# Routing and norms inside the self-attention stage, and a loop of the cross-attention stage written out

**Profile.** The page is one execution under the profiler, slowest core; times in us unless marked ns, Lnnn a source line. Parts: engine busy times, 40 slices in busy tenths (PEclk is TensorE's granted clock), DMA queues, the critical chain, the costliest instruction groups (busy, mean ns, idle before and its releaser), DMA issues. The chain is left out here.

```text
span 3558.0 us, 94637 instructions
## 1 busy us (share of the span) xinstructions
PE 3208.0 (90%) x37447; PEld 2531.4 (71%) x37447; DVE 1983.9 (56%) x3752; ACT 1562.7 (44%) x3120; POOL 1203.3 (34%) x1010
## 2 busy tenths in 40 slices
PE   8669999999999994699997528999999999999996
PEld 6547777777777773577776517777888788787885
DVE  5135454545454546445545204777777777777775
ACT  3235454454454442343441114555555555555542
POOL 1012222222222221212112352555554554555543
PEclk9789999999999996899996559999999999999997
DMA  4551211212121215422212253444434444444531
GB/s 154 194 189 58 60 57 55 63 54 59 55 62 53 65 42 226 194 72 85 83 48 89 102 214 100 157 152 157 163 130 156 141 155 149 158 150 159 164 105 47
DMA packets 263252, 407.02 MB, mean 114 GB/s; under 512 B 85859, under 2 KB 151524, under 8 KB 248422
## 3 DMA queue, kind: packets, MB, share of 16 engines
q1 hardware_dynamic: 226982, 288.95, 25.3%
q10 hardware_dynamic: 18752, 63.25, 4.6%
q0 software_dynamic: 17280, 51.41, 3.9%
HBM read 288.48 MB, written 121.32 MB: 115 GB/s over the span
## 5 line engine op out<-in xcount | busy, mean ns | idle before, releaser
L1877 PE MATMUL e_bank_k<-e_xt,e_w 128*128 128x512 f32 x1824 | 498.4, 411 | 2.4 <-ACT e_kt L2148 2.4
L1797 POOL TENSOR_TENSOR e_w<-e_raw,e_w 128x1024 fp32r<-128x1024 f32 x152 | 366.6, 2436 | 156.5 <-ACT e_w L2117 156.1
L627 PE MATMUL c_bank_k<-c_cth,c_wk 128*128 128x512 f32 x1536 | 416.0, 412 | 0.8 <-DVE c_vend L920 0.8
L627 PE MATMUL c_bank_k<-c_wv,c_cth 128*128 128x512 f32 x1536 | 413.8, 410 | 0.0
L1877 PEld LDWEIGHTS e_bank_k<-e_xt,e_w 128*128 128x128 f32 x1824 | 324.8, 190 | 75.8 <-issue 9.4
L788 ACT ACTIVATE c_probs<-c_bank_s,c_negmax 128x257 f32<-128x257 f32 x512 | 237.1, 474 | 287.7 <-DVE c_negmax L874 240.3
L868 DVE COPY c_v<-c_bank_k 128x512 f32<-128x512 f32 x256 | 177.0, 691 | 292.5 <-PE c_bank_k L627 290.6
L627 PEld LDWEIGHTS c_bank_k<-c_cth,c_wk 128*128 128x128 f32 x1536 | 271.7, 190 | 82.7 <-issue 26.4
L627 PEld LDWEIGHTS c_bank_k<-c_wv,c_cth 128*128 128x128 f32 x1536 | 269.5, 188 | 80.2 <-issue 26.0
L2175 ACT ACTIVATE e_ex<-e_ex 128x512 f32<-128x512 f32 x304 | 189.9, 630 | 249.6 <-DVE e_ex L2352 248.9
L1877 PE MATMUL e_bank_k<-e_w,e_oth 128*128 128x512 f32 x912 | 244.5, 411 | 7.2 <-POOL e_oth L1824 7.2
(11 more groups left out here) (242 smaller groups left out, 5931.4 us busy)
## 6 DMA issues: line engine op xcount, KB each, us to landing
e_raw<-w SPq DMA_DIRECT2D x76, 1024.0 KB, 6.3
e_vw<-values_scratch SPq DMA_DIRECT2D x152, 256.0 KB, 4.0
c_ct<-ctx_t SPq DMA_DIRECT2D x128, 256.0 KB, 3.2
rows_scratch<-c_pad ACTq DMA_DIRECT2D x4, 5168.0 KB, 21.3
e_xr<-rows_scratch SPq DMA_DIRECT2D x19, 1024.0 KB, 5.4
values_scratch<-e_vs SPq DMA_DIRECT2D x76, 256.0 KB, 2.0
xn_scratch<-n_xt ACTq DMA_DIRECT2D x16, 1024.0 KB, 5.9
a_xn<-xn_scratch ACTq DMA_DIRECT2D x16, 1024.0 KB, 6.8
```

What stands on the lines that cost most here:

```text
L627: last = nc.tensor.matmul(bank_k[k][:], lhs, rhs, start=(c == 0 and q == 0), stop=(c == CC - 1 and q == 2))
L1797: nc.gpsimd.tensor_tensor(w[m][1][:, c], raw[RAW[m]][:, c], w[m][0][:, c].bitcast(F32), ALU.subtract).then_inc(s_w_split, 1)
L1877: last = nc.tensor.matmul(bank_k[bank][:], lhs, rhs, start=(c == 0 and q == 0), stop=(c == C - 1 and q == 2))
```

**Old kernel.**

| what | us |
|---|---|
| three runs, median | 3556.13 |
| the profiled execution: its own time | 3559.76 |
| the profiled execution: span | 3558.0 |
| cross-attention until its last store is issued | 1361.0 |
| second norm, first load to the next stage's first load | 1364.3 to 1441.4 |
| self-attention, to the first load of routing | 1441.4 to 1907.5 |
| routing, to the first load of the expert stage | 1907.5 to 2102.0 |
| experts | 2102.0 to 3558.0 |

**Reference program.**

```python
x = x + cross(_layernorm(x), ctx, ctx)          # 16 heads of 32, weights 512x512 and 256x512
qkv = _layernorm(x) @ w_qkv + b_qkv             # self-attention, 16 heads of 32, 32 keys per query
x = x + softmax(q @ k.T * SCALE) @ v @ w_proj + b_proj
h = _layernorm(x)
probs = softmax(h @ router_w + router_b)        # 4 experts
_, top2 = top_k(probs, 2)
for e in range(4):                              # tokens of the sequence that chose e, in order
    member = (top2 == e).any(-1)
    y = attention_e(h[member]) @ wo[e] + bo[e]
    x = x + where(member, probs[..., e], 0) * y
```

**Patch.** The second norm, the self-attention stage and the routing stage become one stage, `self_phase`, written out over its eight supertiles. It loads the rows of a supertile two ahead, norms them on POOL, transposes them on PE and splits them on ACT and DVE (`rows_hi`, `rows_lo`). It takes the statistics of each output tile from SBUF, norms it on POOL (`row`), and runs transposes, router product and choice of the supertile before (`m = s - 1`) between the products of this one. Its rows are written by 8 indirect DMAs a supertile (`scatter`). Since the counts of the experts are not known then, each expert gets a region of 4096 rows in the buffer and the pad fill grows with it from 9,792 to 17,984 rows. Scores are formed head by head from unpadded keys, in two halves, into two banks that one tile uses together and that the transposes share. In the cross-attention stage the loops over tiles are written out. The expert stage reads the first row of each run from a table.

```diff
+REGIONS = EXPERTS * TOK + (EXPERTS - 1) * N + 2 * HALO
...
-            with eng.Fori(1, TILES - 1) as i:
+            for i in range(1, TILES - 1):
...
-            with sp.Fori(1, TILES - 2) as i:
+            for i in range(1, TILES - 2):
...
-                lo = k * (COMP // 4)
-                for a, b in ((lo, lo + 2432), (lo + 2432, lo + COMP // 4)):
+                lo = k * (REGIONS // 4)
+                for a, b in ((lo, lo + 4480), (lo + 4480, lo + REGIONS // 4)):
                     rows = min(P, b - a)
                     act.dma_start(comp_d[a:b].rearrange("(k p) c -> p k c", p=rows),
...
+def self_phase(nc, scale, w_d, bias_d, bo_d, x_d, y_d, rw_d, rb_d, comp_d, tab_d, exp_d):
...
+            def normalise_rows(n, tiles):
+                if 0 in tiles:
+                    pool.wait_ge(s_mv, SUP * n + SUP)
+                    due(pool, s_norm_x, SUP * n)
+                    nc.gpsimd.tensor_scalar(rstd[:], mv[:, :, 1], EPS, 1.0, ALU.add, ALU.mult).then_inc(s_eps, 1)
+                    pool.wait_ge(s_eps, n + 1)
+                    nc.gpsimd.tensor_tensor(rstd[:], rstd[:], power[:], ALU.pow).then_inc(s_rstd, 1)
+                    pool.wait_ge(s_rstd, n + 1)
+                for t in tiles:
+                    nc.gpsimd.tensor_scalar(xi[:, t, :], xi[:, t, :], mv[:, t, 0:1], rstd[:, t:t + 1],
+                                            ALU.subtract, ALU.mult).then_inc(s_norm_x, 1)
...
+            def row(s, t):
+                i = SUP * s + t
+                b = t % 2
+                pool.wait_ge(s_y_mv, i + 1)
+                due(pool, s_row, i - 1)
+                nc.gpsimd.tensor_scalar(y_rstd[b][:], y_mv[b][:, 1:2], EPS, 1.0, ALU.add, ALU.mult)\
+                    .then_inc(s_y_eps, 1)
+                pool.wait_ge(s_y_eps, i + 1)
+                nc.gpsimd.tensor_tensor(y_rstd[b][:], y_rstd[b][:], power[:, 0:1], ALU.pow).then_inc(s_y_rstd, 1)
+                pool.wait_ge(s_y_rstd, i + 1)
+                nc.gpsimd.tensor_scalar(rows[s % 2][:, t, 0:D], y[b][:], y_mv[b][:, 0:1], y_rstd[b][:],
+                                        ALU.subtract, ALU.mult).then_inc(s_row, 1)
+            def scatter(s):
+                pool.wait_ge(s_place, 2 * s + 2)
+                pool.wait_ge(s_weight, s + 1)
+                pool.wait_ge(s_row, SUP * s + SUP)
+                pool.wait_ge(s_meta, 10 + 3 * s + 3)
+                for t in range(SUP):
+                    for k in range(2):
+                        nc.gpsimd.indirect_dma_start(comp_d, bass.IndirectOffsetOnAxis(ap=place[:, k, t:t + 1], axis=0),
+                                                     rows[s % 2][:, t, :], None).then_inc(s_put, 16)
...
+            for s in range(SUPERS):
+                more = s + 2 < SUPERS
+                normalise(s, 0)
+                if more:
+                    normalise_rows(s + 2, (0, 1))
+                normalise(s, 1)
+                if more:
+                    normalise_rows(s + 2, (2, 3))
+                number_rows(s)
+                normalise(s, 2)
+                output_lo(s, 0)
+                normalise(s, 3)
+                output_lo(s, 1)
+                output_lo(s, 2)
+                row(s, 0)
+                output_lo(s, 3)
+                row(s, 1)
+                row(s, 2)
+                if s:
+                    scatter(s - 1)
+                row(s, 3)
+            scatter(LAST)
+            pool.wait_ge(s_put, 16 * 2 * TILES)
...
+                for c in range(C):
+                    last = nc.tensor.transpose(bank_s[bank][:, c * P:(c + 1) * P], xi[:, t, c * P:(c + 1) * P], ident[:])
+                last.then_inc(s_spot[bank], 1)
...
+                for c in range(C):
+                    last = nc.tensor.matmul(bank_s[bank][:, t * EXPERTS:(t + 1) * EXPERTS], xt[t % 2][:, c, :],
+                                            rw[:, c, :], start=(c == 0), stop=(c == C - 1), skip_group_check=True)
+                last.then_inc(s_xt_used, 1)
...
+                    due(pe, s_shift, i)
+                    for odd in range(2):
+                        if odd:
+                            pe.wait_ge(s_scores_half, i + 1)
+                        for g in range(C):
+                            for q in range(TILE_SEQ):
+                                at = slice(t * P + LQ * q, t * P + LQ * q + LQ)
+                                for k in range(2):
+                                    r = 2 * odd + k
+                                    head = slice(DH * r, DH * r + DH)
+                                    col = odd * P + g * LQ
+                                    last = nc.tensor.matmul(bank_s[k][LQ * q:LQ * q + LQ, col:col + LQ],
+                                                            qt[head, g, at], kt[head, g, at],
+                                                            start=True, stop=True, skip_group_check=True)
+                        last.then_inc(s_scores if odd else s_scores_half, 1)
...
                 queries(0)
                 sums(0)
                 queries(1)
+                turn_routed(m, 0)
                 sums(1)
                 queries(2)
+                turn_routed(m, 1)
+                logits(m, 0)
                 project(0)
+                turn_routed(m, 2)
+                logits(m, 1)
                 sums(2)
                 queries(3)
+                turn_routed(m, 3)
+                logits(m, 2)
                 project(1)
+                turn_rows(s + 2, 0)
+                logits(m, 3)
                 sums(3)
                 keys(0)
+                turn_rows(s + 2, 1)
                 project(2)
+                turn_rows(s + 2, 2)
                 keys(1)
+                turn_rows(s + 2, 3)
                 project(3)
+                ranks(m)
                 keys(2)
                 keys(3)
...
+            pe.wait_ge(s_const, 1)
+            for t in range(SUP):
+                turn_rows(0, t)
+            pe.wait_ge(s_x_split, SUP)
+            for m in (Q, K):
                 pe.wait_ge(s_w_split, m + 1)
                 for g in range(C):
                     turned_product(m, g, 0, m)
-
-            supertiles(pe, lambda e: wait(pe, s_seen, (s_w_split, 4 * e + 3)), body)
+            for t in range(SUP):
+                turn_rows(1, t)
+            for s in range(SUPERS):
+                body(s)
+            turn_routed(LAST, 0)
+            for t in range(1, SUP):
+                turn_routed(LAST, t)
+                logits(LAST, t - 1)
+            logits(LAST, SUP - 1)
+            ranks(LAST)
...
+                statistics(s + 2)
                 shift(0)
                 total_of(0)
                 shift(1)
                 turn(0)
+                shift(2)
                 total_of(1)
                 turn(1)
+                shift(3)
                 total_of(2)
                 output(0)
                 turn(2)
                 total_of(3)
...
                 add_bias(0)
                 add_bias(1)
                 turn(3)
                 residual(0)
                 output(2)
                 residual(1)
+                rows_lo(s + 2, 0)
+                route_logits(m)
                 output(3)
+                rows_lo(s + 2, 1)
+                route_choice(m)
+                rows_lo(s + 2, 2)
                 add_bias(2)
                 residual(2)
+                rows_lo(s + 2, 3)
                 add_bias(3)
                 residual(3)
...
-    xn_d = nc.dram_tensor("xn_scratch", (SUPERS, 2, P, C, N), F32).ap()
     x1_d = nc.dram_tensor("x1_scratch", (TILES, P, D), F32).ap()
-    comp_d = nc.dram_tensor("rows_scratch", (COMP, ROW), F32).ap()
+    comp_d = nc.dram_tensor("rows_scratch", (REGIONS, ROW), F32).ap()
     values_d = nc.dram_tensor("values_scratch", (COMP, D), F32).ap()
     table_d = nc.dram_tensor("table_scratch", (SUPS, 8), F32).ap()
-    expert_d = nc.dram_tensor("expert_scratch", (1, SUPS), I32).ap()
+    expert_d = nc.dram_tensor("where_scratch", (2, SUPS), I32).ap()
     norm_phase(nc, "n0", x_t, None, q=(w[0], bias_p[0, :, 0], q_d))
     cross_phase(nc, x_t, q_d, ctx, ctx_t, w_k, w_v, w[1], bias_p[0], bias_o[0:1], vl_d, x1_d, comp_d)
-    norm_phase(nc, "n1", x1_d, xn_d)
-    attention_phase(nc, "a", 1, SELF_SCALE, w[2:6].rearrange("(l m) p c n -> l m p c n", m=4), bias_p[1:2],
-                    bias_o[1:2].unsqueeze(1), xn_d, x1_d, out_t)
-    route_phase(nc, out_t, r_w, r_b.broadcast_to([P, EXPERTS]), comp_d, table_d, expert_d)
+    self_phase(nc, SELF_SCALE, w[2:6], bias_p[1], bias_o[1:2], x1_d, out_t, r_w, r_b.broadcast_to([P, EXPERTS]),
+               comp_d, table_d, expert_d)
...
-                sp.dma_start(xr[:], comp_d[bass.ds(n * N + HALO, N), 0:D].rearrange("(t p) d -> p t d", p=P))\
+                sp.dma_start(xr[:], comp_d[bass.ds(first_row(n) + HALO, N), 0:D].rearrange("(t p) d -> p t d", p=P))\
```

(306 more changed lines are left out.)

874 lines of the change are left out of this document (304 added, 570 removed).

**After the run.** The kernel now needs 2.3% less time.

The kernel after takes 3474.89 us (median of four runs, 3471.05 to 3478.55), against 3557.47 us before (the median of four runs of that kernel): a ratio of 0.977, with a 95% interval of 0.9752 to 0.9788. The profiled execution, the fastest of the four, has a span of 3469.3 us, 88.7 less than before; the medians differ by 82.6.

A forecast was written before the change was run, and what follows sets the result against it. Bounds: ACT held by the pad fill, latency and DMA in second norm and routing, PE alone in self-attention supertiles. Sum: 77 + 193 + 5 - 74 - 12 - 45 - 42 = 102 us less, 3454 us, range 3405 to 3505.

The forecast's parts named there:

- the head: Start of the new self-attention stage: the first norm now stands there, adding about 12 us to the path.
- The pad fill: Start of cross-attention: grows 1.84 times, 50 us to 92, 42 us more, all on the path ahead of the first exponentials.
- The supertiles: Self-attention: router work 5 us, transposes of incoming rows 2.5, split scores and shared-bank waits 3; 10.5 us on seven, 74 us.
- The stores: Self-attention: a supertile's scatter, 8 of the 64 indirect DMAs, takes 10 us on POOL and fits beside PE.
- the strongest way to the other side: In-order POOL and DVE queues cost 15 us a supertile, longer cross-loop code 1 us a tile: about 3590 us; slower 0.05.
- The end: End of the self-attention stage: the last supertile's routing and scatter add about 45 us to the path.
- The written-out loop: Cross-attention loops over tiles: writing them out gains 0 to 10 us, counted as 5.
- The 1 us a tile that longer code might have cost: Cross-attention loop: part of the way to a slower kernel, its longer code costing 1 us a tile.

**Why the prediction was right, and what it mis-sized.**

The prediction was 3454 us in a range of 3405 to 3505; measured were 3474.9, which is 82.6 us less than before where 102 were forecast. The direction and the mechanism held; one size, the head, was far off.

**The main cause.** Two stages that TensorE (PE) mostly waited through went away: the second norm (77.1 us, with PE busy for 28.9) and routing (194.5 us, with PE busy for 81.6). Their work now runs beside or between the products of the self-attention stage, where a supertile takes 64.5 us instead of 54.75. Over seven supertiles that costs 61.7 us, and what follows the last supertile's first store takes 60.5 us where routing and the rest of self-attention took 207.4. The stretch from the norm's first load to the expert stage's first load went from 737.8 to 606.6 us, 131.2 less, while the larger pad fill gave 44.7 of that back.

**The pad fill: right.** It was expected to grow with its rows and to add 42 us, all on the path; it added 44.7. ACT's issue of the eight DMAs takes 95.1 us instead of 49.8, and its first exponentials stand behind them. With the same bytes written in 31 pieces beside the cross-attention tiles the kernel took 3385.6 us, and PE's wait on those exponentials fell from 91.1 to 2.9 us. What costs is the issue of large DMAs in one go ahead of those exponentials, not the 39 MB: ACT issues a piece in 0.63 us. Place and size changed together, so which of them does it is open. The Trainium skill's page "DMA: Bandwidth & Descriptors", section "Issuing engines are not separate DMA queues", says that the time a sequencer takes to initiate a DMA is usually small against the DMA itself. The traces agree for a piece of 1.2 MB, 0.63 us against 8.3 us until it has landed. They do not agree for the fill in one go: the issue of the eight DMAs lasted about as long as the engines moved the data, 95 us at a DMA share of 1.04.

**The supertiles: right in kind, 12 us too dear.** 10.5 us on each of seven were forecast, 74 us, and 61.7 came. In the middle of the stage it is 9.8 us a supertile: the router's transposes and product (2.4 and 3.8 us busy), the transposes of the incoming rows (2.4) and scores that take 6.2 us instead of 4.3, with busy times that overlap a little. The forecast had 5 us for the router, 2.5 for the incoming rows, and 3 for scores in two halves and waits on a shared bank; the scores became 1.9 us dearer, and PE waited 0.4. The trace counts two matmuls for each router product, 256 in the routing stage where the forecast speaks of 128, which its sum does not use. The forecast took the full price for every supertile, though the first has no routing of a supertile before it (58.3 us between its first store and the next, about 7 of the 12 us) and the last two have no rows to bring in (61.9 us between their first stores). That PE alone sets the pace was tested: with the router product run twice, its 3.6 us more lengthened the period by 3.6 us, to 68.1. The same router work is also cheaper in its new place: in the routing stage, at a granted clock of 0.50 (1.2 GHz), its product and transposes kept PE busy 54.8 and 34.8 us, 11.2 us a supertile, and at clock 1.00 (2.4 GHz) it is 6.2:

```profile
L2757 PE MATMUL r_bank_l<-r_rw,r_xt 128*128 128x4 f32 x256 | 54.8, 338 | 0.0
L2749 PE MATMUL r_turned<-r_ident,r_rows 128*128 128x128 f32 x128 | 34.8, 429 | 17.3 <-DVE r_rows L2665 17.3
```

The kernel after shows both levels for one tile's router product: 0.95 us in the middle of the stage at clock 1.00, and 1.84 us at its end at 0.51.

**The stores: right.** The 64 indirect DMAs, which followed one another for 80 us, were expected to fit beside PE. They do: eight a supertile take 7.8 us of POOL's 38.7, and PE is idle for 0.6 us of the period. What the prediction named as the strongest way to the other side, the queues of POOL and DVE holding PE up by 15 us a supertile, did not come.

**The end: nearly right.** About 45 us were given to the last supertile's routing and stores behind self-attention. They take 47.7 us (60.5 less the 12.8 that self-attention itself had left before), at a granted clock of 0.51 in the last 44 us.

**The head: the step that was mis-sized.** The prediction said that the first norm "now stands at the stage's head (about 12 us)", and names no row for that size. The head grew by 31.0 us. The first rows land late because they share the DMA engines with 4 MB of weights (their statistics begin 13.5 us after the stage's start, and 8.3 with three of the four loads put behind them), POOL needs 2.07 us for a tile's norm, and each transposed tile goes through one PSUM bank, 2.2 to 2.65 us from tile to tile, for two supertiles. With the rows ahead of three weight loads, the first norm on VectorE and two banks in turn, the kernel took 3462.2 us, 12.3 less, the first product came 11.6 us earlier and the second set of transposes took 4.4 us less. How the 12.3 us divide among the three was not tried. Of the head's growth 17.0 us remain (87.6 against 70.6): the first product still comes 8.4 us later after the stage's start than in the kernel before, and the first store 8.6 us later after that product. The cause of these was not tried either, and 3.5 us of the second part are the second set of transposes.

**The written-out loop: 0 instead of 5 us.** The cross-attention stage from its first exponential to its last store takes 1155.67 us before and 1155.66 after, and the kernel with the loops rolled up takes 3474.5. The 1 us a tile that longer code might have cost did not come either.

Put into the prediction's sum, what was measured is 77.1 + 194.5 + 0 - 61.7 - 31.0 - 47.7 - 44.7 = 86.5 us less; the expert stage's 2.1 us and 0.1 us between stages make it 88.7. Of the 19 us by which the head was too small, the supertiles gave 12 back: that the total came so near is in part luck, two sizes missed in opposite directions.

**What to carry to other kernels.**

A stage in which PE mostly waits, at half clock, can be taken into one that PE fills, if its operations fit into the idle time of the other engines; the price is then the PE instructions that move with it, at full clock, and can be read from the old stage's rows. Look at the head and the end for themselves: there no earlier products cover the moved work, and here they cost 31.0 and 47.7 us, of which a faster norm, a second bank and later weight loads gave 12.3 back. And a bulk transfer that is issued in one go ahead of work holds its issuing engine and that work: here the same bytes in 31 pieces between the tiles were worth 89 us, as much as the whole change.

**What was not expected of the hardware.**

- The same norm of a 128x512 tile (subtract and multiply by values per partition) takes 2.07 us on POOL and 0.54 us on VectorE, a factor of 3.9. The Trainium skill's "GPSIMD Engine Reference", section "4.1 Engine selection", calls two-input elementwise work about twice as slow there and one-input work "roughly line-rate". The measurement does not agree for this operation with one tile as input.
- Scores from unpadded keys, 512 instructions of 32x32, keep PE busy 6.2 us a supertile; with zeros between the heads, 128 instructions of 128 rows over 128 columns, it was 4.3 us. On PE the arithmetic that the zeros waste was cheaper than the instructions that avoid it. ACT's 16 copies into the padded layout, 10.9 us a supertile, became 4 of 2.8 us in all in return, and no run tried the padded keys in the new stage.
- 1.2 MB of DMA writes in each tile of 36 us, beside the loads of the context, lengthened the cross-attention stage by nothing that shows (1154.83 us against 1155.66), and ACT issued each in 0.63 us.
